# Three counting passes per tile instead of four in the search for the 102nd largest key, one instruction per guess, and a new static order of the local stage

## What was changed

- Each tile is counted three times and its guess is moved twice; before, it was counted four times and moved three times. The two moves have the weights 1.0 and 0.6 (before: 1.0, 0.8, 0.6).
- `guess` is one VectorE instruction that writes five columns, from five constants which GpSimd puts down once (`kcoef`). Each `move` is one VectorE instruction; the first writes two columns.
- The order of the instructions in an iteration of the local stage is another one on ScalarE, VectorE and TensorE. Some work moves from one iteration to the next: the transposes of the local probabilities of batch 0, their evacuation and the first two counts belong to tile i-2 where they belonged to tile i-1, and `local_scores(i, 0)` of VectorE is one iteration earlier.
- In the routed experts of batch 0 every step has one count; before, the third step of each group had two.

```diff
--- before.py
+++ after.py
...
@@ -260,6 +259,15 @@
         def landed(n):
 
             return n % 4, 16 * (n // 4 + 1)
+
+        AIM = KTOP - 8
+        Z = normal_quantile(AIM / S)
+        SIGMA = math.sqrt(math.pi / 2) / (S // 2)
+        MOVE = -0.5 * SIGMA * math.sqrt(2 * math.pi) * math.exp(Z * Z / 2) / S
+        STEP = (MOVE * 1.0, MOVE * 0.6)
+        OVER = float(S - 2 * AIM)
+        SEARCH = (Z * SIGMA, STEP[0], STEP[1], Z * SIGMA - OVER * STEP[0], Z * SIGMA - OVER * (STEP[0] + STEP[1]))
+        GUESS = (0, 5, 7)
 
         turns = [(proj[:], HD), (predin[:], HD), (bank[:], HD), (memout[:], HD), (pred2[:], HD), (gateW[:], P)]
 
@@ -337,6 +345,8 @@
             pool.iota(krank[:], pattern=[[2, 16]], base=S - 2 * (KTOP - 1), channel_multiplier=0,
                       allow_small_or_imprecise_dtypes=True).then_inc(q["cst"], 1)
             pool.memset(gelu[:], 1.0).then_inc(q["filled"], 1)
+            for n, value in enumerate(SEARCH):
+                pool.memset(kcoef[:, n:n + 1], value).then_inc(q["k_coef"], 1)
             for dst, pattern, base, along in ((lane[:], [[1, P]], 0, 0), (lane1[:], [[1, 1]], 1, 1), (tile_no[:], [[1, RT]], 0, 0),
                                               (pair_t[:], [[1, 2 * NT]], 0, 0), (spare[:], [[P, RT]], 2 * S + 1, 1)):
                 pool.iota(dst, pattern=pattern, base=base, channel_multiplier=along,
@@ -502,22 +512,22 @@
                     act.wait_ge(q["b_se0"], t + 1)
                     act.wait_ge(q["k_abs"], t)
                 else:
-                    act.wait_ge(q["k_cnt"], t * 3)
+                    act.wait_ge(q["k_cnt"], t * 2)
                     act.wait_ge(q["k_c3"], t)
                 if t > 0:
-                    act.wait_ge(q["k_up"], t * 4 - 2)
+                    act.wait_ge(q["k_up"], t * 3 - 1)
                 act.activation(sjunk if t < NT else ajunk[:, 0:S // 2], s_all[:, t, 0:S // 2], ACT.Abs, accum_out=kabs[:]).then_inc(q["k_abs"], 1)
 
             def count(t, r):
 
-                act.wait_ge(q["k_up"], t * 4 + (r + 2))
-                if r == 3 and t < NT:
+                act.wait_ge(q["k_up"], t * 3 + (r + 2))
+                if r == 2 and t < NT:
                     act.wait_ge(q["s_lo"], 4)
                     if t >= 2:
                         act.wait_ge(q["k_c3"], t - 1)
-                act.activation(under[:, t % 2, :] if r == 3 and t < NT else ajunk, s_all[:, t, :], ACT.Sign,
-                               scale=-1.0, bias=col(kguess, t * 4 + r),
-                               accum_out=col(kcount, t) if r == 3 else ksum[:]).then_inc(q["k_c3" if r == 3 else "k_cnt"], 1)
+                act.activation(under[:, t % 2, :] if r == 2 and t < NT else ajunk, s_all[:, t, :], ACT.Sign,
+                               scale=-1.0, bias=col(kguess, 8 * t + GUESS[r]),
+                               accum_out=col(kcount, t) if r == 2 else ksum[:]).then_inc(q["k_c3" if r == 2 else "k_cnt"], 1)
 
             act.wait_ge(q["w4_done"], 2)
 
@@ -526,30 +536,28 @@
                 act.activation(om[:], om[:], ACT.Exp).then_inc(q["mem_e"], 1)
 
             for i in range(0, NT + 3):
-                if 0 <= i - 3 < NT:
-                    local_sum_out(i - 3, 1)
-                if 0 <= i - 3 < NT:
-                    count(i - 3, 3)
+                if 0 <= i - 2 < NT:
+                    count(i - 2, 0)
+                if 0 <= i - 2 < NT:
+                    local_exp(i - 2, 1)
+                if 0 <= i - 2 < NT:
+                    turned_local(i - 2, 0)
+                if 0 <= i - 2 < NT:
+                    count(i - 2, 1)
                 if i == 0:
                     memory_exp()
                 if 0 <= i - 1 < NT:
                     local_exp(i - 1, 0)
+                if 0 <= i - 3 < NT:
+                    count(i - 3, 2)
+                if 0 <= i - 2 < NT:
+                    local_sum_out(i - 2, 0)
                 if 0 <= i - 1 < NT:
                     spread(i - 1)
-                if 0 <= i - 1 < NT:
-                    count(i - 1, 0)
+                if 0 <= i - 3 < NT:
+                    local_sum_out(i - 3, 1)
                 if 0 <= i - 2 < NT:
                     turned_local(i - 2, 1)
-                if 0 <= i - 1 < NT:
-                    local_exp(i - 1, 1)
-                if 0 <= i - 1 < NT:
-                    count(i - 1, 1)
-                if 0 <= i - 2 < NT:
-                    local_sum_out(i - 2, 0)
-                if 0 <= i - 1 < NT:
-                    turned_local(i - 1, 0)
-                if 0 <= i - 1 < NT:
-                    count(i - 1, 2)
             act.wait_ge(q["b_sn"], 1)
 
             def sparse_exp(m, s):
@@ -618,8 +626,8 @@
                     if t is not None:
                         if k == 0:
                             spread(t)
-                        if k in (2, 4, 6, 7):
-                            count(t, (2, 4, 6, 7).index(k))
+                        if k in (2, 4, 6):
+                            count(t, (2, 4, 6).index(k))
 
             def turn_in(b, j):
                 n = RT * b + j
@@ -649,14 +657,12 @@
                         silu_rows(b, j)
                     if t is not None and step == 0:
                         spread(t)
-                    if t is not None and step == 2:
-                        count(t, 2)
                     if j + 2 < RT:
                         turn_in(b, j + 2)
                     if j >= 1:
                         turn_out(b, j - 1)
                     if t is not None:
-                        count(t, (0, 1, 3)[step])
+                        count(t, step)
 
             sparse_tail(0)
             second_norm(0)
@@ -806,34 +812,35 @@
                                          ALU.add).then_inc(q[f"b_no{b}"], 1)
 
 
-            AIM = KTOP - 8
-            Z = normal_quantile(AIM / S)
-            SIGMA = math.sqrt(math.pi / 2) / (S // 2)
-            MOVE = math.sqrt(2 * math.pi) * math.exp(Z * Z / 2) / S
-            DAMP = (1.0, 0.8, 0.6)
-
             def guess(t):
+
                 dve.wait_ge(q["k_abs"], t + 1)
-                dve.tensor_scalar(kstep[:], kabs[:], -0.5 * MOVE * SIGMA, None, ALU.mult)
-                dve.tensor_scalar(col(kguess, t * 4), kabs[:], Z * SIGMA, None, ALU.mult).then_inc(q["k_up"], 1)
+                dve.tensor_scalar(kguess[:, 8 * t:8 * t + 5], kcoef[:], kabs[:, 0:1], None, ALU.mult).then_inc(q["k_up"], 1)
 
             def move(t, r):
-                dve.wait_ge(q["k_cnt"], t * 3 + (r + 1))
-                dve.wait_ge(q["k_up"], t * 4 + (r + 2))
-                dve.tensor_scalar(kmove[:], ksum[:], -float(S - 2 * AIM), kstep[:, 0:1], ALU.add, ALU.mult).then_inc(q["k_u"], 1)
-                dve.wait_ge(q["k_u"], t * 3 + (r + 1))
-                dve.scalar_tensor_tensor(col(kguess, t * 4 + (r + 1)), kmove[:], DAMP[r], col(kguess, t * 4 + r), ALU.mult,
-                                         ALU.add).then_inc(q["k_up"], 1)
+
+                dve.wait_ge(q["k_cnt"], t * 2 + (r + 1))
+                dve.wait_ge(q["k_up"], t * 3 + (r + 2))
+                if r == 0:
+                    dve.scalar_tensor_tensor(kguess[:, 8 * t + 5:8 * t + 7], ksum[:, 0:1].to_broadcast([P, 2]), kguess[:, 8 * t + 1:8 * t + 2],
+                                             kguess[:, 8 * t + 3:8 * t + 5], ALU.mult, ALU.add).then_inc(q["k_up"], 1)
+                else:
+                    dve.tensor_scalar(kguess[:, 8 * t + 7:8 * t + 8], ksum[:], kguess[:, 8 * t + 2:8 * t + 3],
+                                      kguess[:, 8 * t + 6:8 * t + 7], ALU.mult, ALU.add).then_inc(q["k_up"], 1)
 
             def keep(t):
 
-                dve.wait_ge(q["k_up"], t * 4 + 5)
-                dve.scalar_tensor_tensor(kwork, s_all[:, t, :], col(kguess, t * 4 + 3), s_all[:, t, :], ALU.is_lt,
+                dve.wait_ge(q["k_up"], t * 3 + 4)
+                if t > 0:
+                    dve.wait_ge(q["k_m2"], t)
+                dve.scalar_tensor_tensor(kwork, s_all[:, t, :], col(kguess, 8 * t + 7), s_all[:, t, :], ALU.is_lt,
                                          ALU.mult).then_inc(q["k_y"], 1)
 
 
             def eight(t, half):
                 dve.wait_ge(q["k_y" if half == 0 else "k_r"], t + 1)
+                if half == 0:
+                    dve.wait_ge(q["thr_r"], t + 1)
                 dve.memset(tick[:], 0.0)
                 dve.max(k16[:, 8 * half:8 * half + 8], kwork).then_inc(q["k_m1" if half == 0 else "k_m2"], 1)
 
...
@@ -895,25 +902,20 @@
                 dve.tensor_scalar(snmax[:], smax[:], -1.0, None, ALU.mult).then_inc(q["b_sn"], 1)
 
             dve.wait_ge(q["a_ev"], 3 * NT + 6)
+            dve.wait_ge(q["k_coef"], len(SEARCH))
             for i in range(0, NT + 3):
+                if 0 <= i - 2 < NT:
+                    move(i - 2, 1)
                 if 0 <= i - 3 < NT:
-                    inverse_local(i - 3, 1)
+                    eight(i - 3, 1)
+                if 0 <= i - 2 < NT:
```

(127 more changed lines are left out.)

## The program it belongs to

```python
# x: 2 x 1024 x 128, head size 32, scale = 32 ** -0.5
h = layernorm(x) * (1 + ca) + sa
def local(h):                              # "local" head: all 1024 keys
    q, k, v = split(h @ local_qkv_w, 3)
    return softmax(q @ k.T * scale) @ v
def sparse(h):                             # "sparse" head: the 102 largest keys of each row
    q, k, v = split(h @ sparse_qkv_w, 3)
    scores = q @ k.T * scale
    kth = top_k(scores, 102)[0][..., -1:]
    return softmax(where(scores >= kth, scores, -1e9)) @ v
x = x + ga * (concat([local(h), sparse(h), memory(h), prediction(h)]) @ warboss_w + warboss_b)
h = layernorm(x) * (1 + cb) + sb
# feed-forward: 8 shared experts for all rows, and the best 2 of 8 routed experts for each row
x = x + gb * (0.5 * shared(h) + 0.5 * routed(h))
```

## Where the time went without the edit

| | before |
|---|---|
| median of 3 runs | 478.26 us (478.01 to 478.78) |
| profiled execution | 477.42 us, span 475.4 us, granted clock 0.92 |
| busy in the span: PE (matmul) | 384.1 us (81%) |
| busy: DVE (VectorE) | 300.7 us (63%) |
| busy: ACT (ScalarE) | 272.5 us (57%) |
| L518, ACT, the counting pass, 128x1024 | mean 1153 ns, 56 with one destination and 8 with the other |
| L509, ACT, `spread`, 128x512 | mean 630 ns |
| L823 and L825, DVE, the two instructions of `move` | mean 205 and 159 ns |
| L817 and L818, DVE, the two instructions of `guess` | mean 146 and 142 ns |
| L831, L838, L843, DVE, `keep`, `eight`, `strike` | mean 1279, 1222, 1208 ns |

### Profiler output for the unedited kernel

The page is one execution under the profiler, slowest core; times in us unless marked ns, Lnnn a source line. Parts: engine busy times, 40 slices in busy tenths (PEclk is TensorE's granted clock), DMA queues, the critical chain, the costliest instruction groups (busy, mean ns, idle before and its releaser), DMA issues. The chain is left out here.

```text
span 475.4 us, 7446 instructions
## 1 busy us (share of the span) xinstructions
PE 384.1 (81%) x2270; PEld 251.8 (53%) x2270; DVE 300.7 (63%) x846; ACT 272.5 (57%) x492; POOL 117.3 (25%) x164
## 2 busy tenths in 40 slices
PE   1689898888885776877799999849768889999970
PEld 1557444444444664455455555537654546667750
DVE  1854889999999466592767777754756722453224
ACT  2145488888888385632778888735853224555430
POOL 5530110000000000004355543230000235656330
PEclk9999999999998697698999999995967979999995
DMA  7980000000000001001011111000010311122104
GB/s 169 322 263 0 2 0 3 0 1 1 2 0 1 2 0 40 7 1 34 22 34 34 34 34 30 17 24 0 1 44 1 103 25 39 52 61 57 29 23 138
DMA packets 21863, 19.61 MB, mean 41 GB/s; under 512 B 6125, under 2 KB 17125, under 8 KB 21829
## 3 DMA queue, kind: packets, MB, share of 16 engines
q1 hardware_dynamic: 16432, 11.88, 8.5%
q0 software_dynamic: 3216, 6.21, 5.5%
q10 hardware_dynamic: 2180, 1.09, 0.8%
HBM read 14.06 MB, written 5.11 MB: 40 GB/s over the span
## 5 line engine op out<-in xcount | busy, mean ns | idle before, releaser
L402 POOL DMA_INDIRECT et<-rows_scratch,rows_from x46 | 45.6, 992 | 189.8 <-DVE rows_to L1066 141.3
L1183 PE MATMUL pb<-w,et 128*128 x184 | 90.6, 616 | 1.2 <-ACT et L627 1.2
L518 ACT ACTIVATE early<-s_all,kguess 128x1024 bf16<-128x1024 f32 x56 | 64.6, 1153 | 20.7 <-DVE kguess L825 11.9
L1111 DVE TENSOR_TENSOR el<-silu,pb 128x512 f32<-128x512 f32 x46 | 31.3, 681 | 67.4 <-ACT silu L635 67.4
L1183 PEld LDWEIGHTS pb<-w,el 128*128 128x128 f32 x368 | 47.0, 194 | 39.9 <-issue 39.9
L1183 PE MATMUL pb<-qk,qs 128*128 128x512 f32 x128 | 59.5, 600 | 3.1 <-ACT el L485 2.1
L1183 PE MATMUL pb<-w,el 128*128 x368 | 51.7, 284 | 12.4 <-ACT el L640 8.1
L409 POOL DMA_INDIRECT y_scratch<-et,rows_to x46 | 45.1, 982 | 52.9 <-DVE et L1119 46.8
L1283 PE MATMUL pb<-ident,el 128*128 128x128 f32 x256 | 39.5, 305 | 16.7 <-DVE el L943 11.5
L1283 PEld LDWEIGHTS pb<-ident,el 128*128 128x128 f32 x256 | 32.7, 157 | 30.9 <-issue 15.6
L1183 PEld LDWEIGHTS pb<-w,et 128*128 128x128 f32 x184 | 32.0, 194 | 27.1 <-issue 25.7
(11 more groups left out here) (236 smaller groups left out, 647.7 us busy)
## 6 DMA issues: line engine op xcount, KB each, us to landing
w<-in_L_ffn_w_e_dram SPq DMA_DIRECT2D x2, 2048.0 KB, 12.5
x_sb<-y_scratch SPq DMA_DIRECT2D x16, 128.0 KB, 2.3
rows_scratch<-x_sb SPq DMA_DIRECT2D x4, 256.0 KB, 2.3
out_dram<-x SPq DMA_DIRECT2D x8, 128.0 KB, 1.9
et<-rows_scratch,rows_from POOLq DMA_INDIRECT x46, 2.7
y_scratch<-et,rows_to POOLq DMA_INDIRECT x46, 2.3
x_sb<-in_L_attn_x_dram ACTq DMA_DIRECT2D x1, 512.0 KB, 5.9
x_sb<-in_L_attn_x_dram SPq DMA_DIRECT2D x1, 512.0 KB, 6.7
```

The costliest lines, as they stand in the source:

```text
L402: pool.indirect_dma_start(out=rows_in[:, n % 4, :], out_offset=None, in_=rows_d[b], in_offset=bass.IndirectOffsetOnAxis(ap=rows_from[:, b, ...
L518: act.activation(under[:, t % 2, :] if r == 3 and t < NT else ajunk, s_all[:, t, :], ACT.Sign, scale=-1.0, bias=col(kguess, t * 4 + r), ac ...
L1111: dve.tensor_tensor(gu_r[:, n % 2, :], silu[:, j % 3, :], bank_of(2 + n % 2), ALU.mult).then_inc(q["r_gu"], 1)
L1183: return pe.matmul(out, lhsT, rhs, start=start, stop=stop)
```

## Forecast, written ahead of the run

VectorE was taken to pace the local stage, with TensorE close behind and the floor of the routed groups; 478.3 - 7 (local) - 6 (routed) - 0.3 (shared) = 465 us, range 458 to 471 us.

## Measured

Run time went down by 5.1%.

The changed kernel takes 453.57 us (median of 4 runs, 452.88 to 454.05), the one before 478.13 us (median of 4); the ratio is 0.9494, 95% interval [0.9474, 0.9514]. The forecast was 465 us with a range of 458 to 471 us: the direction was right, the size was not. The profiled execution after has a span of 451.6 us against 475.4 us, 23.8 us less.

What follows compares the result with a forecast made beforehand.

Steps and rivals of the forecast that it cites:

- TensorE's floor in the routed group: Routed experts, batch 0: TensorE's own work, about 10.5 us of an 11.48 us group, limits the gain to 0.8 us x 7 groups = 6 us.
- the clock: Named risk, no size given: the result is worse if the granted clock falls while TensorE works more densely.
- The local stage: Local search stage: VectorE sets the pace and loses about 0.85 us; iteration 12.04 to 11.1 us, 7 us in all.
- the case that it named as the better one: Local stage: the new order reaches TensorE's floor of 10.7 us an iteration, so the total beats 465 us.
- The shared experts: Shared experts: the missing count gives at most 0.5 us; the sum takes 0.3 us.
- The risk that was named: Search: two moves leave some row over 8 ranks from the aim; full search runs for a batch, some 715 us; slower 0.06.

## Afterwards

### Why the prediction was right in direction and wrong in size

**The main cause of the gain is in the routed experts of batch 0.** There ScalarE no longer runs a counting pass that waited 1.16 us for VectorE's new guess while two evacuations for TensorE stood behind it. That stage went from 84.3 to 71.8 us, 12.5 of the 23.8 us. Three kernels put a pass ahead of the two evacuations again, in the changed kernel. What each was longer than the changed kernel (us, from the starts of VectorE's products):

| ahead of the two evacuations | first two groups | each of the next five | whole stage |
|---|---|---|---|
| the kernel before | +4.8 | +1.54 | +12.5 |
| an added pass of 1.15 us that waits 0.94 us, nothing more on VectorE | +4.0 | +1.34 | +10.7 |
| no added pass, the last one moved there, where it waits 1.05 us | +3.0 | +0.66 | +6.8 |
| an added pass with its operand ready | +0.6 | +0.31 | +2.2 |

The moved pass also made the last step 0.5 us longer. So neither the wait nor the pass alone makes up the sum; it is a late pass ahead of work that TensorE waits for. The 1.7 us that the second line lacks are near the 1.3 us that guess and move as two instructions cost in this stage. The Trainium skill says in "PSUM — Partial Sum Buffer", section "Engine vs sequencer instructions", that ScalarE's queue is a strict FIFO; the trace agrees, since before the evacuation starts at 292.63 us, where the pass of 291.48 us ends, though its transpose had ended at 290.90 us and ScalarE was idle until 291.48.

**Step that failed: TensorE's floor in the routed group.** The prediction gave that group 6 us over seven groups, since it took TensorE's own work to be 3.5 us a step, 10.5 us a group. The group came down to 9.9 to 10.05 us. The windows view of the group before has TensorE busy for 10.60 of 11.48 us, but that is more than the work needs. The kernel before shows the same work without a search, in the routed experts of batch 1:

```profile
397.38 0.69 DVE L1111 TENSOR_TENSOR el<-silu,pb 128x512 f32<-128x512 f32 x1 [2.27 <-ACT silu L635]
400.54 0.69 DVE L1111 TENSOR_TENSOR el<-silu,pb 128x512 f32<-128x512 f32 x1 [2.27 <-ACT silu L635]
```

That is 3.16 us a step, 9.5 us a group. With it the same reasoning would have allowed up to 2 us a group, and the stage gave 1.5 us in each steady group. The Trainium skill, in "Perfetto Trace Analysis", section "Identifying the Most-Contended Engine", warns that the busy share of matmuls does not measure how near TensorE is to its limit; 10.60 us busy against 9.5 us for the same work bear that out here. Nor was TensorE alone the floor after: its row shows no gap in a steady group, yet with guess and move as two instructions again on VectorE the stage was 1.3 us longer.

**A term that the prediction did not have: the clock in the first two groups.** They gave 4.8 us, not twice 1.5. The prediction named the clock only as a risk, should it fall as TensorE works more densely; here it was the standstills that it fell behind. Before, the late pass kept TensorE idle for 2.74 us in the first group, and then it ran at 1.2 GHz for about 3.5 us; after, the same wait is 0.80 us, and the granted clock stays at 1.00 in the whole stage. The first product behind that wait, before and after, and the clock before:

```profile
235.33 1.93 PE L1183 MATMUL pb<-w,el 128*128 x8 [2.74 <-ACT el L640]
```

```profile
224.53 1.15 PE L1187 MATMUL pb<-w,el 128*128 x8 [0.80 <-DVE et L1125]
```

```profile
236.60:238.60 2.00, 2.00 (x10) 1.86 (x9) 1.75 (x4) 1.52 (x5) 0.85 (x1) 0.50 0.00 0
```

Both kernels with a waiting pass ahead of the evacuations had the low clock again, behind 2.34 and 2.35 us of idle time; the one with the ready pass did not, behind 0.72 us. So part of the price of the late pass is paid at the lower clock. One step of the second group took 4.23 us before, where the same step of the later groups took 3.28 us.

**The local stage: the size was near, the reason was half wrong.** The prediction gave 7 us, as VectorE set the pace and 0.85 us of its work went; it measured 8.6 us, 12.04 to 10.79 us an iteration. But VectorE's busy time fell by 0.50 us with the old order and by 0.69 us with the new one, not by 0.85. A fused move took 0.21 or 0.27 us where the pair had taken 0.21 and 0.16 us, and with guess and move as two again VectorE was busy only 0.13 us more. Also, VectorE was idle for 0.72 us an iteration before, and not only in the one wait of 0.36 us. With the same work in the old order the iteration stayed at 11.61 us, while TensorE's wait for ScalarE's evacuation grew to 1.15 us. And in the new order neither the second instructions of VectorE (10.82 us) nor one more pass of ScalarE (10.79 us) lengthened it by more than 0.03 us. So saved work gave 3.6 us and the new order 5.0 us, which moves the transposes away from the evacuation they waited for. The iteration came near the 10.7 us that the prediction took for TensorE's floor, the case that it named as the better one and did not choose. That this is the floor is not shown: with the old order the view has TensorE busy for 10.46 us with the same work.

**The shared experts and the rest.** The prediction had at most 0.5 us for the shared experts and nothing elsewhere. The stretch between the end of the first search and the routed experts gave 1.1 us; among the altered kernels with the same code there it took 70.0 to 70.7 us, against 70.0 after and 71.1 before, so part of this can be scatter. From the last routed product to the end, where no line of the work changed, the kernel was 2.5 us shorter. In the eight profiled kernels the stretch from there to the first routed product of batch 1 took 80.1 to 80.2 us in three, the kernel before among them, and 77.3 to 77.9 us in five, the changed one among them. The mean granted clock was 0.81 in the three; in the five it was 0.85, but 0.82 in one of them. What sets them apart in the trace is one place: in the three, TensorE runs at 1.2 GHz for about 3 us just ahead of that product. Before:

```profile
385.70:388.70 3.00, 3.00 (x4) 1.28 (x5) 0.00 (x0) 0.07 (x1) 1.39 (x2) 0.50 0.28 44
```

After, at the same place:

```profile
363.70:366.70 3.00, 3.00 (x9) 1.32 (x8) 0.69 (x1) 0.95 (x2) 2.06 (x3) 1.00 0.25 44
```

The last part of the stretch takes 13.7 us in the three and 12.0 us in the five, 1.7 of the 2.7 us. Both values occur among the altered kernels, whose code is the same there, and TensorE's idle times just ahead are the same as well (1.56 and then 0.58 us in both kernels here). What makes one or the other is left open; it was not tried.

**The risk that was named.** Two moves might have left a row outside the 16 candidates, and the full search would have taken 240 us by the prediction's own factors (8 tiles x 25 passes x 1.2 us), some 705 us in all and not 715. It did not run: from the test of batch 0 to the first masked tile is 2.34 us after and 2.33 us before, and from the flag that would start the search of batch 1 (L859, L866) to its first masked tile 3.41 us after and 3.40 us before.

### What to carry to other kernels

Before an instruction is dropped from an engine that works in order, look at what stands behind it: its price is its wait and its length, as far as they delay the first work behind it that another engine needs. The same pass cost 0.3 us a group where its operand was there and 1.3 us where it waited, and more in the first groups, where the longer standstill of TensorE was followed by the lower clock. To size a stage's floor, find a stretch of the same trace that does the same work without the part to be removed, rather than reading its busy time or subtracting idle times. And after work is taken off the busiest engine ask whether the order lets the next engine use the room.

### What the runs showed of the hardware that was not expected

Unchanged code took 77.3 to 77.9 us or 80.1 to 80.2 us in different kernels, and 1.7 us of the difference lie where TensorE ran at 1.2 GHz for about 3 us in three of eight kernels and at 2.4 GHz in the others, behind the same idle times. A difference of 2.7 us in 450 us is as large as some of the terms looked for here, so two totals (with the two-instruction moves, and with the pass that waits for nothing) would have told the wrong story without the stages' own lengths.

In the routed experts of batch 0 the granted clock fell to 1.2 GHz behind idle times of TensorE of 2.34, 2.35 and 2.74 us in three kernels, and stayed at 2.4 GHz behind 0.71 to 1.15 us in the other five. At the lower clock the eight products behind the wait took 1.93 to 2.07 us, and 1.15 us at the upper one.
